# A decoder layer on one core: cross-attention scores from 64-row halves instead of stacked 128-row operands, in a new order of work

**Trace summary.** How to read it: one execution, slowest core, us unless ns; L and a number is a source line. 1 busy time by engine, 2 the same in 40 slices (tenths; PEclk the granted TensorE clock), 3 DMA queues, 4 the chain that set the end, 5 groups by cost and what they waited for, 6 DMA issues and landing times. The chain is left out here.

```text
span 1853.4 us, 50879 instructions
## 1 busy us (share of the span) xinstructions
PE 1581.8 (85%) x15009; PEld 1421.8 (77%) x15028; DVE 1486.3 (80%) x6209; ACT 1043.5 (56%) x2181; POOL 1030.2 (56%) x1156
## 2 busy tenths in 40 slices
PE   5378898888888899888888888888888899848898
PEld 4268888888888888888888888888888888734366
DVE  5567888888888888888888888888888888539886
ACT  2145555555555555555555555555555555429975
POOL 0046666666666666666666666666666666623000
PEclk8699999999999999999999999999999999979999
DMA  5033333333333333333333333333333333332045
GB/s 165 26 82 76 94 93 91 92 90 91 91 90 93 90 90 87 87 86 86 86 86 87 90 93 93 93 93 93 93 93 93 93 93 82 82 103 91 23 161 181
DMA packets 139173, 171.72 MB, mean 93 GB/s; under 512 B 18560, under 2 KB 122240, under 8 KB 139136
## 3 DMA queue, kind: packets, MB, share of 16 engines
q1 hardware_dynamic: 135680, 168.89, 34.3%
q10 hardware_dynamic: 3456, 2.37, 0.5%
HBM read 45.36 MB, written 25.17 MB: 38 GB/s over the span
## 5 line engine op out<-in xcount | busy, mean ns | idle before, releaser
L602 POOL TENSOR_TENSOR shifted<-scores,score_max 128x512 f32<-128x512 f32 x256 | 264.6, 1039 | 298.0 <-DVE score_max L1125 297.0
L608 POOL TENSOR_TENSOR exp_t<-exp_copy,exp_t 128x512 f16<-128x512 f32 x256 | 301.1, 1176 | 132.4 <-ACT exp_copy L962 132.4
L1125 DVE CUSTOM_DVE_ANT_0 scores<-banks,mask 128x128 f32<-128x128 f32 x1024 | 235.8, 286 | 78.3 <-PE banks L796 65.8
L796 PE MATMUL banks<-k_stack,q_stack 128*128 128x128 f16 x2048 | 159.2, 221 | 76.0 <-DMA q_stack<-q_t 49.5
L796 PEld LDWEIGHTS banks<-k_stack,q_stack 128*128 128x128 f16 x2048 | 121.4, 98 | 107.7 <-issue 62.9
L947 ACT ACTIVATE v_nat<-banks 128x512 f16<-128x512 f32 x128 | 77.1, 602 | 211.3 <-PE banks L109 210.1
L107 PE MATMUL banks<-ctx_t,cross_Wk 128*128 128x256 f32 x512 | 153.5, 300 | 26.1 <-DVE ctx_t L1093 25.1
L594 POOL TENSOR_TENSOR k_t<-kv_copy,k_t 128x512 f16<-128x512 f32 x128 | 150.2, 1182 | 30.0 <-ACT kv_copy L950 30.0
L804 PE MATMUL banks<-ident,shifted 128*128 128x128 f32 x1024 | 157.5, 276 | 9.8 <-POOL shifted L602 9.8
L960 ACT ACTIVATE exp_t<-banks 128x512 f16<-128x512 f32 x256 | 154.1, 602 | 15.2 <-PE banks L109 11.2
L962 ACT ACTIVATE exp_copy<-banks 128x512 f32<-128x512 f32 x256 | 156.3, 610 | 0.0
(11 more groups left out here) (245 smaller groups left out, 5723.1 us busy)
## 6 DMA issues: line engine op xcount, KB each, us to landing
k_stack<-k_t SPq DMA_DIRECT2D x256, 256.0 KB, 4.7
q_stack<-q_t SPq DMA_DIRECT2D x512, 64.0 KB, 2.0
x_in<-in_x_dram SPq DMA_DIRECT2D x32, 256.0 KB, 2.7
ctx_in<-in_ctx_dram SPq DMA_DIRECT2D x32, 256.0 KB, 2.8
x_residual<-x SPq DMA_DIRECT2D x64, 128.0 KB, 1.7
x_normalised<-normed SPq DMA_DIRECT2D x32, 256.0 KB, 2.2
shared<-x_normalised SPq DMA_DIRECT2D x8, 1024.0 KB, 5.4
shared<-x_residual SPq DMA_DIRECT2D x16, 512.0 KB, 3.8
```

What stands on the lines that cost most here:

```text
L602: pool.tensor_tensor(shifted[:, q % 2], scores[:, q % 2], score_max[:, q % 2, :].unsqueeze(2).to_broadcast([P, QUAD, P]), ALU.subtract).th ...
L608: pool.tensor_tensor(exp_t[:, q % 2, LO], exp_copy[:, q % 2], exp_t[:, q % 2, HI], ALU.subtract).then_inc(exp_split, 1)
L796: mm = pe.matmul(bank[:, tile(h)], q_stack[:, parity, t, tok(b)], k_stack[:, part, parity, t, tok(b)], start=(part == HI), stop=(part == LO))
L1125: op = dve.tensor_tensor_reduce(scores[:, q % 2, h, :], sc_bank(q)[:, tile(h)], mask[:, b, :], 1.0, NEG, ALU.add, ALU.max, score_max[:, q ...
```

**Timings so far.**

| | before |
|---|---|
| time, median of 3 (lowest to highest) | 1856.58 us (1853.37 to 1858.12) |
| the profiled execution: its time, its span | 1855.2 us, 1853.4 us |
| PE busy | 1581.8 us (85%) |
| DVE busy | 1486.3 us (80%) |
| ACT busy | 1043.5 us (56%) |
| POOL busy | 1030.2 us (56%) |
| score matmuls | 2048, 159.2 us busy |
| q_stack copies | 512 DMAs, 64.0 KB each, 2.0 us from issue to landing |
| k_stack copies | 256 DMAs, 256.0 KB each, 4.7 us |
| DMA traffic | 171.72 MB |

**Task.**

```python
x = x + attn(layernorm(x))                      # window, compressed and top-64 attention, one head
def xattn(q, k, v, mask, Wq, Wk, Wv, Wo, num_heads):
    qh, kh, vh = proj_heads(q, Wq), proj_heads(k, Wk), proj_heads(v, Wv)   # b, 16, 128, 64
    scores = jnp.einsum('bhqd,bhkd->bhqk', qh, kh) + mask
    probs = jax.nn.softmax(scores, axis=-1)
    ctx = jnp.einsum('bhqk,bhkd->bhqd', probs, vh)
    return jnp.einsum('bse,de->bsd', ctx.transpose(0, 2, 1, 3).reshape(b, s, -1), Wo)
x = x + xattn(layernorm(x), ctx, ctx, mask, Wq, Wk, Wv, Wo, 16)
x = x + ffn(layernorm(x))                       # quantised, two passes over the whole tensor
```

**Change tried.** The stacks and their DMAs are gone. The scores read `q_t` and `k_t` directly, on 64 rows of the array for a head: heads of even number on rows 0 to 63 into one bank, heads of odd number on rows 64 to 127 into the other, in turns, three products each. Two quads are made by one job, and a quad now holds four heads of one parity. `q_t` holds all queries of a pair. The lists of jobs of all engines are put in another order. The order of the PE is shown; those of POOL, ACT and DVE are rearranged to match.

```diff
-            def stack_queries(m, n):
-            def stack_keys(n):
...
-                def score(q, n):
-                    if q == 0:
-                        pe.wait_ge(k_stacked, n * 128 + 128)
-                    if q < 4:
-                        pe.wait_ge(q_stacked[q], n * 64 + 128)
-                    b, t0 = q // QUAD, 2 * (q % QUAD)
-                    pe.wait_ge(sc_free, quad(n, q))
-                    bank = sc_bank(q)
+                def scores(m, n):
+                    if m < 2:
+                        for k in J_Q[2 * m:2 * m + 2]:
+                            evacuated(k, n)
+                        pe.wait_ge(kv_split, max(KV.index(k) for k in J_K[2 * m:2 * m + 2]) + n * len(KV) + 1 + FREE)
+                    b, t0 = m // 2, 4 * (m % 2)
+                    pe.wait_ge(sc_free, quad(n, 2 * m + 1))
                     for h in range(QUAD):
-                        t, parity = t0 + h // 2, h % 2
-                        for part in (HI, LO):
-                            mm = pe.matmul(bank[:, tile(h)], q_stack[:, parity, t, tok(b)],
-                                           k_stack[:, part, parity, t, tok(b)], start=(part == HI), stop=(part == LO))
-                    mm.then_inc(sc_full, 1)
+                        for x, (qp, kp) in enumerate(((HI, HI), (HI, LO), (LO, HI))):
+                            for parity in range(2):
+                                rows = slice(64 * parity, 64 * parity + 64)
+                                mm = pe.matmul(sc_bank(parity)[:, tile(h)], q_t[rows, qp, t0 + h, tok(b)],
+                                               k_t[rows, kp, t0 + h, tok(b)], start=(x == 0), stop=(x == 2))
+                                if h == QUAD - 1 and x == 2:
+                                    mm.then_inc(sc_full, 1)
...
-                    wait_apart(dve, sc_full, quad(n, q))
+                    wait_apart(dve, sc_full, quad(n, q - q % 2 + 1))
```

More of the change, by code:

```diff
@@ L493, in landing, with read_by @@
                     bank.rearrange("p (h d) -> p h d", d=DH))
+        def read_by(k):
+            if k == J_CTX:
+                return J_K + J_VV
+            if k == J_X1:
+                return J_Q
+            return (J_G, J_V0, J_V1, J_RAW) if k == J_X else (J_RAW,) if k == J_G else (J_AO,) if k in (J_V0, J_V1, J_PT0, J_PT1) else ()
         block = ctx.enter_context(nc.Block())
@@ L549, in body @@
                     load_mask(0, i)
+                if back:
+                    store_x2(0, i - 1)
                 if ahead:
                     load_context(i + 1)
+                if back:
+                    store_x2(1, i - 1)
                 if front:
[L553 to L560, removed]
                     load_mask(1, i)
                 if back:
-                    store_x2(1, i - 1)
                     store_normed(i - 1)
@@ L637, in body @@
                     exp_lo(1, i - 1)
[L638 to L640 removed]
+                if front:
+                    lo(J_K0, i)
                 if ahead:
@@ L643, in body @@
                 if back:
+                    exp_lo(2, i - 1)
+                    keep_x1(i - 1)
+                    shift(5, i - 1)
                     exp_lo(3, i - 1)
[L645 to L649, removed]
+                    shift(6, i - 1)
+                    exp_lo(4, i - 1)
                 if front:
                     reciprocal_deviation(i, moments_x1, moments1, var_eps1, eps_x1, rstd1, rstd_x1)
+                if back:
+                    shift(7, i - 1)
+                if front:
+                    lo(J_K1, i)
                     lo(J_K2, i)
                 if back:
-                    exp_lo(4, i - 1)
-                    shift(6, i - 1)
-                    shift(7, i - 1)
+                    exp_lo(5, i - 1)
+                    exp_lo(6, i - 1)
                 if front:
@@ L659, in body @@
                 if back:
-                    exp_lo(5, i - 1)
+                    exp_lo(7, i - 1)
+                if front:
+                    lo(J_VV0, i)
                 if ahead:
                     add_output_bias(i + 1)
-                if back:
-                    exp_lo(6, i - 1)
-                    exp_lo(7, i - 1)
                 if front:
+                    lo(J_VV1, i)
                     shift(0, i)
-                    lo(J_VV0, i)
-                    lo(J_VV1, i)
                     exp_lo(0, i)
-                    lo(J_VV2, i)
                     shift(1, i)
-                    keep_x1(i)
                 if back:
@@ L677, in body @@
                     shift(2, i)
+                    shift(3, i)
+                    lo(J_VV2, i)
                     lo(J_VV3, i)
+                    shift(4, i)
             body(-1, False, False, True)
@@ L818, in weigh @@
                     for h in range(QUAD):
-                        head = QUAD * (q % QUAD) + h
+                        head = 2 * QUAD * (q % QUAD // 2) + 2 * h + q % 2
                         mm = split_products(pe, bank[:, h * VW:(h + 1) * VW], hilo(exp_t[:, q % 2], h),
@@ L837, in output @@
                     mm.then_inc(bj_full, 1)
+                if front:
+                    keys(0, i)
+                    keys(1, i)
                 if back:
                     weigh(0, i - 1)
-                    exp_transpose(1, i - 1)
-                    score(3, i - 1)
                 if front:
                     probs_transpose(0, i)
-                    keys(0, i)
                 if back:
-                    score(4, i - 1)
-                    exp_transpose(2, i - 1)
-                    score(5, i - 1)
+                    scores(3, i - 1)
+                    exp_transpose(3, i - 1)
                 if front:
                     probs_transpose(1, i)
-                    keys(1, i)
+                    keys(2, i)
                 if back:
-                    exp_transpose(3, i - 1)
-                    score(6, i - 1)
                     weigh(1, i - 1)
+                    exp_transpose(4, i - 1)
+                if ahead:
+                    x_transpose(i + 1)
                 if front:
@@ L859, in body @@
                 if back:
-                    score(7, i - 1)
-                    exp_transpose(4, i - 1)
+                    weigh(2, i - 1)
+                    heads_transpose(0, i - 1)
                 if ahead:
[L863 to L868, removed]
+                    fold_value(0, i + 1)
                     fold_query(i + 1)
                 if back:
-                    heads_transpose(0, i - 1)
+                    exp_transpose(5, i - 1)
+                    exp_transpose(6, i - 1)
                     weigh(3, i - 1)
@@ L874, in body @@
                     fold_value(1, i + 1)
+                    raw_scores(i + 1)
                 if back:
[L876 to L879, removed]
+                    weigh(4, i - 1)
                 if front:
                     keys(3, i)
-                if back:
-                    exp_transpose(6, i - 1)
-                if front:
                     x1_transpose(i)
                 if back:
-                    weigh(4, i - 1)
+                    exp_transpose(7, i - 1)
                     heads_transpose(1, i - 1)
@@ L890, in body @@
                     values(0, i)
-                    queries(0, i)
+                    queries(1, i)
                 if back:
-                    exp_transpose(7, i - 1)
                     weigh(5, i - 1)
                 if front:
-                    queries(1, i)
+                    queries(0, i)
                 if back:
@@ L900, in body @@
                 if front:
-                    values(1, i)
-                    queries(2, i)
+                    scores(0, i)
                 if back:
@@ L905, in body @@
                 if front:
-                    score(0, i)
-                    queries(3, i)
+                    values(1, i)
                 if back:
                     heads_transpose(2, i - 1)
+                if front:
+                    queries(2, i)
+                if back:
                     heads_transpose(3, i - 1)
                 if front:
+                    queries(3, i)
                     exp_transpose(0, i)
-                    values(2, i)
-                    score(1, i)
                 if back:
@@ L917, in body @@
                 if front:
-                    values(3, i)
-                    score(2, i)
+                    values(2, i)
+                    scores(1, i)
                 if ahead:
                     context_transpose(i + 1)
+                if front:
+                    values(3, i)
+                    exp_transpose(1, i)
+                    scores(2, i)
+                    exp_transpose(2, i)
             body(-1, False, False, True)
@@ L934, in hi @@
                     act.wait_ge(fj_full, fj(i, k))
[L935 to L940, removed]
+                    late = [u for u in read_by(k) if fj(iteration(-1, u), u) > fj(iteration(0, k), k)]
```

(113 more changed lines are left out.)

47 lines of the change are left out of this document (13 added, 34 removed).

**Predicted.** TensorE was taken to bound the loop over pairs, VectorE close behind. Gains of 49.5 + 24.6 + 30 + 29, 133 us, less about 20 and 27, made 86 us less: 1770 us, 1710 to 1835 in 8 cases of 10.

**After the run.** Faster: a run takes 2.9% less time than it did.

The changed kernel takes 1802.03 us (median of 4, 1800.75 to 1803.28) against 1855.55 us for the kernel before on the same chip: 53.5 us less, a ratio of 0.9711 with a 95% interval of 0.9694 to 0.9728. The profiled execution took 1802.63 us.

The account below looks back on a forecast made before the run.

Parts of the forecast that it names:

- the wait for xn: TensorE's wait for the normalised x before its transpose: most of 44.9 us expected to go, booked as 30 us.
- the matmuls: Score matmuls on PE: 96 a pair, halves side by side, cost as much as 48; 0.9 us less a pair, 29 us.
- waits that come up elsewhere: Deduction from the summed gain for DVE waits that appear at other places: about 27 us.
- the score banks: Scores need both banks free, no longer overlapping add_mask; the 21.0 us for score_max may double, about 20 us lost.
- The waits for stacked queries and ctx_t: TensorE's waits for the stacked queries, 49.5 us, and before the context transpose, 24.6 us: both expected to go.
- VectorE begins to bound: DVE, with 39.2 us of work a pair in fixed order, begins to bound; no pairs under 43 us expected.
- The strongest way to the other side: Score halves don't run side by side: matmuls cost 57 us more, only the query wait is won back; about 1884 us.

**Why the prediction was right, and where it wasn't.**

**That the kernel gets faster, and by about how much.** The forecast was 1770 us, in a range of 1710 to 1835; measured were 1802.03, 53.5 us less instead of 86. Sign and range held. The sum behind them held only in part, and its errors partly cancelled: it booked too much gain for the wait for xn and for the matmuls and too little loss for waits that come up elsewhere, but at the score banks a loss of 20 us where there was a gain of about 21. That the total comes near is partly luck.

**The main cause.** The gain is idle time of TensorE that went away, 5.01 us a pair to 3.26, and most of it needs both halves of the change. With the new scores put into the old order of jobs the kernel took 1844.14 us, 11.5 less than before; the other 42 us come when the new order is added. The iterations show why the first half brings so little. With the new scores in the old order, an iteration at full clock took 46.48 us, 1.28 less than the 47.76 of the kernel before, which would be 40 us in all. But in 13 of 20 iterations TensorE's granted clock fell to its lower level behind a cluster of waits, and those took 47.87 us: 0.91 us a pair on average, some 28 us, was lost again. In the changed kernel none of 20 iterations has such a fall, and one takes 46.16 us. So of the 42 us that come with the order, about 28 are the clock that stays up and about 10 are shorter iterations at the same clock. With the new order and the copies put back the kernel took 2496.97 us, as the DMA queue needs 7.06 us to issue the key copies and 5.68 for two queries, and TensorE waited up to 11.3 us for them. (This holds for the one placing of the copies that was tried.)

**The waits for stacked queries and ctx_t would go.** Right: both (49.5 and 24.6 us) are gone from the trace. But it was wrong to book the first as gain in full. TensorE now waits 1.30 us a pair for VectorE to finish the last queries, at the same kind of place where it waited 1.62 for their copies; a further 0.63 us a pair is a wait for a bank. One step that failed is the claim that such waits, unnamed, would cost only 27 us: the two new ones measure 1.93 us a pair, about 60 us.

**The wait for xn would shrink from 44.9 us by 30.** Wrong. It was estimated from TensorE's and VectorE's lists alone (about 7 us against 5 to 6). Measured are 1.21 us a pair against 1.50. GpSimd, 57% busy, stands in the way to xn twice, and the forecast didn't look at it. First, the deviation that the normalisation needs comes from GpSimd, which works 10.2 us without a real gap before it delivers. One more instruction of 1.05 us in that stretch made an iteration 1.00 us longer at full clock, and with the falls of the clock that came with it the kernel took 50.4 us more; with the deviation ready 0.9 us earlier the kernel took 1790.80 us, 11.2 less. Second, the two instructions of the normalisation itself run beside GpSimd and take 1.85 us together (2.40 in the kernel before). In the two runs where they began with GpSimd idle, the new scores in the old order and the halves of the rows one after the other, they took 0.71 and 0.73 us, and TensorE's wait for xn was 0.19 and 0.05 us a pair. Both runs moved other things too, so the share of this second part isn't separated.

**The matmuls would save 0.9 us a pair, 29 us.** The mechanism held, the size not. Two quads take 0.78 us instead of 0.90, and 0.91 in one of the four jobs, so the jobs save about 0.4 us a pair; side by side gives a factor of 1.58 (with the halves one after the other, 24 matmuls took 1.23 us), not the 2 of the forecast. TensorE's busy time didn't fall at all (42.90 us a pair, 42.75 before). With the halves one after the other, 1.25 us more of TensorE a pair, the kernel took 1805.46 us, only 3.4 more. But there the normalisation of the next x was 1.12 us a pair shorter by chance, so it isn't shown how much of the matmul time is hidden in the changed kernel.

**The wait for the score banks would double.** Wrong for the changed kernel, where it is gone from the list. With the new scores in the old order it tripled, 2.04 us a pair against 0.67: a job needs both banks, and there it comes too soon after add_mask of the one before. With the new order added it is gone.

**VectorE begins to bound, no pair under 43 us.** Right in direction. An iteration is now 46.16 us. GpSimd's stretch, between two results of VectorE's list, is on the path: with 1.05 us added there an iteration at full clock took 1.00 us more. VectorE's list is also slower than its work explains, as instructions that begin while GpSimd runs one of its own take longer (1.12 to 1.26 us instead of 0.34 to 0.41 in three groups of them); its busy time rose from 40.46 to 41.53 us a pair. VectorE's own largest wait, 1.56 us a pair for the load of x, was slack: without it the kernel took 1800.88 us.

**The strongest way to the other side**, halves that don't run side by side, was priced at 1884 us. The run in which they don't gave 1805.46 us. The matmuls were not far off (their jobs took 1.36 us a pair more than in the kernel before, against 1.8 forecast). What was wrong is what else the order wins back: besides the wait for the copies, the waits for xn (1.50 us a pair to 0.05), ctx_t (0.82) and the score banks (0.67) went too, where this branch kept the first two and lost 20 us on the third.

What stays open: how the gain of the order splits among its moves, and which of them keeps TensorE's waits from being followed by the lower clock. No move was tried by itself between the two orders. How much a better place for the copies would give, with the stacks kept in the new order, is open as well.

**What to carry to other kernels.**

Before booking a removed wait as gain, ask what the waiting engine meets next in the other engines' lists; here a copy's 1.62 us turned into 1.30 us of waiting for its source. Where engines work through fixed lists, look for a stretch without gaps on the least suspected engine, between one result that it takes and the next that it gives, and test it with one added instruction and one exchange of places; the busy share over the loop doesn't show it. Compare single iterations, and not only their mean, with the granted clock beside each: where some have a fall of the clock and others don't, they tell its price apart from that of the waits. A cheaper way to read an operand and a new order can be worth little apart and much together, so try the two in all four combinations.

**What the runs showed of the hardware.**

Waits of TensorE can cost twice. In the old order with the new scores, waits of 0.85, 1.51 and 0.60 us within 7 us were followed by about 4 us at a granted clock of 0.56 to 0.58, with 256-column matmuls 0.21 us apart instead of 0.12. This came in 13 of 20 iterations, each 1.39 us longer than the 7 others, which had the same waits and kept 1.00. With the added GpSimd instruction, a wait of about 2.1 us stood in every iteration and was followed by the lower clock in every second one, each about 1.3 us longer. The kernel before, with about 5 us of waits a pair, kept 1.00.

One DMA issue of the copies from SBUF to SBUF took 0.7 to 0.9 us of the queue's time, 6.98 us for eight of the keys in the kernel before and 7.06 in the new order, one after the other.

The two normalisations of the next x on VectorE took 2.40 us together in the kernel before and 1.85 in the changed one, where an instruction of GpSimd was running as they began, and 0.71 and 0.73 us in the two runs where GpSimd was idle as they began. Other instructions of VectorE agree: in the changed kernel each of 60 that began while one of GpSimd was running took 1.12 to 1.26 us, and each of 60 of the same kinds that didn't took 0.34 to 0.41. The Trainium skill's page "SBUF — State Buffer", section "Who interferes with whom", says that a `tensor_scalar` on VectorE can take a port pair that it shares with GpSimd, and that whoever comes first holds it for the whole instruction. The trace agrees: the same two `tensor_scalar` instructions differ by a factor of 2.5 to 3.4 with what GpSimd is doing as they begin.
